# Products of u and delta on VectorE instead of GpSimd in a fused four-layer kernel

## The chip, the core and the metric

The kernel runs on one core of a Trainium2 chip. The core has engines that work side by side, each through its own queue of instructions in order: TensorE (PE in the profile, with its weight loads as PEld), VectorE (DVE), ScalarE (ACT), GpSimd (POOL) and SyncE (SP), which here only issues DMA transfers. They wait for each other through semaphores. GpSimd and VectorE work on SBUF; matmuls write to PSUM, which GpSimd does not use here. The metric is the device time of one execution in microseconds, the median of several runs.

## The reference, cut to what matters

32 images of 96 channels and 32 by 32 points pass four layers, each with a normalisation ahead of it and a residual sum. The change lies in the second, a selective scan in four directions k over the 1024 points, with 16 states n for each channel d:

```
delta = softplus(dts + bias)                       # [k, d, l]
dA = exp(d[..., None] * A)                         # d: delta at one point
h = dA * h + (d * u)[..., None] * Bt[:, :, None, :]
y = einsum('bkdn,bkn->bkd', h, Ct)
```

The product `d * u`, one number for each direction, channel and point, is what the change moves. The first layer is a 3 by 3 convolution with weights mixed per image, the third a maximum with a 1 by 1 convolution and a gelu, the fourth a spectral layer over all images at the end.

## The kernel before

**Tiles.** The 4 directions by 96 channels of an image ("sample") are cut into three blocks j of 128 partitions (4 directions by 32 channels). `delta` and `du` are SBUF tiles of 128 by 3 by 1024 numbers, one third for each block. `du[:, j]` is loaded with u by four DMAs of SP (`load_u`, L268, semaphore `u_in[j]`) and then multiplied in place by `delta[:, j]`; from there on it holds the product.

**Units.** For each block and each of the 16 states there is a unit, 48 in a sample, in two halves of 24: first 8 states of the blocks 0, 1, 2, then the other 8. A unit u consists of
- an input product `state = du[:, j] * bt` (POOL, L783, `inputs`), where `bt` is a row of B spread over partitions by DMA. POOL makes it three units ahead. `state` is a ring of 8 buffers, so it first waits for PE's sum of the unit eight before;
- a decay `exp(delta * A)` into PSUM (ACT, L738, `decays`), in a ring of 2 buffers;
- the scan along the 1024 points (DVE, L965, `scan`), which reads the decay from PSUM and the state from SBUF;
- a weighing by a row of C, `ct`: by POOL for 22 units (the odd ones but 11 and 35; L793, `weigh`), by DVE for the other 26 (L971);
- a sum over the states in PSUM (PE, L505, `sum_states`), two units behind; after each eight ACT evacuates the sum (L674, L676, L677, `evacuate`).

**Steps between the units.** Everything else of a sample (its convolution, normalisations, softplus, the third layer) is cut into named steps that stand between the units. One table, `AT`, gives each step a slot on each engine, two slots to a unit, 96 to a sample. During the units of one sample the engines also do the first steps of the next sample (`pre`), the last steps of the one before (`post`), and the softplus of the third block of the same sample (`late`). For delta ACT makes `abs`, `exp` and `log` (L581, L587, L590), and DVE sums them, `dl0` in slot 78, `dl1` in slot 90, `dl2` in slot 5 of the sample itself (L884, `sum_softplus`). POOL then multiplies: `du0` in slot 80, `du1` in slot 92, `du2` in slot 22 (L798, `times_delta`). At the start, ahead of the loop, all steps of sample 0 run one after the other.

**Queues.** SP's queue is in order too: the load of u's third block (`u2`, slot 81) waits until POOL has made the last input product of the old sample, and the rows of B and C that stand behind it wait with it. A semaphore of each engine (`Steps`) counts its steps, so a waiting engine compares one number.

Of the kernel before, what the change touches and what calls it, by code (L numbers as in the profile page):

```python
# [8 lines left out]
ALU = mybir.AluOpType  # L9
# [53 lines left out]


SOFT = ("ab", "ee", "el")
PRE_V = gn_v(1) + ["pa", "po", "r1", "rr", "cv0", "cv1"] + gn_v(2) + ["s1", "b1", "dl0", "dl1"]
PRE_A = (["su1"] + gn_a(1) + ["xp", "er", "wl", "w0", "w1"] + gn_a(2) + ["xs0", "xs1", "xs2", "xf0", "xf1", "xs3",
         "xt0", "xt1", "xd"] + [f"{s}{j}" for j in range(2) for s in SOFT])
PRE_G = ["du0", "du1"]
PRE_P = ["ga1", "gb1", "r", "w0", "w1", "cv0", "cv1", "ga2", "gb2", "xf0", "xf1", "xt0", "xt1",  # L70
         "dt00", "dt01", "dt10", "dt11"]
LATE_V = ["dl2"]
LATE_A = [f"{s}2" for s in SOFT]
LATE_G = ["du2"]
# [4 lines left out]


SLOTS = 2 * UNITS
AT = {'sync': {'in': 46, 'x3': 56, 'x1': 49, 'u0': 65, 'bc': 74, 'u1': 78, 'u2': 81, 'dt': 71}, 'pe': {'dt20': 0, 'dt21': 1, 'ga1': 4, 'gb1': 8, 'cb0': 9, 'cb1': 11, 'r': 14, 'ga3': 20, 'w0': 19, 'gb3': 22, 'w1': 23, 'cv0': 33, 'l0': 39, 'l1': 43, 'cv1': 48, 'ga4': 49, 'gb4': 51, 'ga2': 54, 'gb2': 55, 'c0': 54, 'c1': 55, 'xf0': 61, 'xf1': 64, 'xt0': 67, 'xt1': 68, 'dt00': 71, 'dt01': 73, 'dt10': 80, 'dt11': 84}, 'act': {'sp20': 3, 'sp21': 4, 'rt1': 8, 'xp': 11, 'er': 14, 'wl': 19, 'w0': 24, 'rt3': 28, 'xw': 33, 'mz0': 34, 'w1': 28, 'mz1': 36, 'ge': 45, 'rt4': 51, 'x4': 54, 'c0': 55, 'rt2': 58, 'c1': 58, 'xs0': 60, 'xs1': 61, 'xs2': 63, 'xf0': 64, 'xf1': 65, 'xs3': 66, 'xt0': 69, 'xt1': 70, 'xd': 73, 'sp00': 79, 'sp01': 81, 'sp10': 88, 'sp11': 90, 'z2': 0, 'z0': 77, 'z1': 82, 'su1': 2, 'sq1': 4, 'sq2': 56, 'sq3': 20, 'sq4': 49}, 'pool': {'du2': 22, 'du0': 80, 'du1': 92}, 'dve': {'nm1': 8, 'cb0': 12, 'cb1': 17, 'wl': 18, 'nm3': 29, 'm0': 36, 'm1': 39, 'cv0': 40, 'x3': 46, 'cv1': 55, 'nm4': 53, 'nm2': 60, 'dl2': 5, 'dl0': 78, 'dl1': 90}}
MIX_PIECES, CONV_PIECES = 3, 5

STEP_SLOTS = {"m0": 2, "m1": 2}
# [22 lines left out]
def layers_0_to_2(nc, NB, a, x3d, x1d, keep):  # L108
# [4 lines left out]
    with ExitStack() as ctx:  # L113
# [6 lines left out]
        def sem(name):  # L120
            return keep.enter_context(nc.semaphore(name))
# [44 lines left out]
        po = sb("po", [C, 1])  # L166
# [26 lines left out]
        prev, prea, preg, prep = (Steps(sem(f"pre_{n}"), s) for n, s in  # L193
                                  (("dve", PRE_V), ("act", PRE_A), ("pool", PRE_G), ("pe", PRE_P)))
        latev, latea, lateg, latep = (Steps(sem(f"late_{n}"), s) for n, s in
                                      (("dve", LATE_V), ("act", LATE_A), ("pool", LATE_G), ("pe", LATE_P)))
# [575 lines left out]
        @block.gpsimd  # L772
        def _(pool):
            def inputs(b, p, u):
                half, j, m = place(u)
                if half == 0 and m == 0:
                    wait_step(pool, preg if j < 2 else lateg, b, f"du{j}")
                if j == 0:
                    wait_spread(pool, b_in, b, half, m)
                lb, lu = before(b, u - STATE_RING)  # L780
                if not first(lb, lu):
                    wait_summed(pool, lb, lu)
                nc.gpsimd.tensor_tensor(state[u % STATE_RING][:, :], du[:, j, :], bt[m][:, :],  # L783
                                        ALU.mult).then_inc(dbu_done, 1)
# [15 lines left out]
            def pre(b, p, s):  # L800
                for j in range(2):
                    if s == AT["pool"][f"du{j}"]:
                        times_delta(preg, prev, b, j)

            def late(b, p, s):
                if s == AT["pool"]["du2"]:
                    times_delta(lateg, latev, b, 2)

            def body(i, p, has_post, has_pre):
                for u in range(UNITS):  # L810
                    if u + INPUT_LEAD < UNITS:
                        inputs(i, p, u + INPUT_LEAD)
                    elif has_pre:
                        inputs(i + 1, 1 - p, u + INPUT_LEAD - UNITS)
                    if u >= WEIGH_LAG:
                        weigh(i, p, u - WEIGH_LAG)
                    elif has_post:
                        weigh(i - 1, 1 - p, u - WEIGH_LAG + UNITS)
                    for s in (2 * u, 2 * u + 1):
                        late(i, p, s)  # L820
                        if has_pre:
                            pre(i + 1, 1 - p, s)

            for s in range(SLOTS):
                pre(0, 0, s)
# [8 lines left out]
        def _(dve):  # L834
# [1037 lines left out]
```

## Time and profile before

| What | Value |
|---|---|
| Median of 3 runs | 5852.83 us (5849.86 to 5857.93) |
| The profiled execution | 5855.58 us, of it 5853.7 us span from the first to the last instruction |
| POOL | 5402.2 us busy, 92% of the span, 2340 instructions |
| DVE | 5131.9 us, 88%, 4064 instructions |
| PE | 5084.6 us, 87%; weight loads 35% beside it |
| ACT | 3321.3 us, 57% |

The loop over the samples runs from about 90 to 5510 us; in the 340 us behind it, the spectral layer, POOL does nothing. The first scan of a sample follows that of the sample before after 169.7 us in the mean, alternately some 168 and 171. Shares over the whole span mix these parts, so the loop is read in stretches of whole samples. An idle time before an instruction is named by what ended it; a wait for two things is put down to the later one.

### The profile page before, as it was taken

To read this page: it belongs to the slowest core of one execution; us is meant where nothing else is said; L and a number is where in the kernel's file an instruction comes from. 1 tells how busy PE (TensorE), PEld (TensorE's weight loads), DVE (VectorE), ACT (ScalarE), POOL (GpSimd) and SP (SyncE) were. 2 spreads that over 40 slices of the span, in tenths; PEclk is the share of its full clock that TensorE was granted. 3 is DMA by queue.
4 is the path that set the end of the run, shared out by engine and by line. 5 is a ranking of instruction groups with operands and counts; after the bars stand their busy time and mean duration, and the time that the engine had idled before them with its cause. 6 is when DMAs were issued, how large, how long until landed. Compare 5 with 4: busy or idle time off the path is not lost. (4 is left out here: it accounts for less than half of the span.)

```text
span 5853.7 us, 54902 instructions
## 1 busy us (share of the span) xinstructions
PE 5084.6 (87%) x11424; PEld 2072.0 (35%) x11424; DVE 5131.9 (88%) x4064; ACT 3321.3 (57%) x3938; POOL 5402.2 (92%) x2340
## 2 busy tenths in 40 slices
PE   5889988888988888898988888888888889888788
PEld 2333333333333333333333333333333333333232
DVE  4899989889998989899998899999888999988794
ACT  3566556656565556656555665655565665555340
POOL 4999999999999999999999999999999999999600
PEclk8999999999999999999999999999999999998996
DMA  4544444455354444544444454444445444454316
GB/s 111 125 121 101 122 122 127 101 122 131 94 127 119 123 107 114 136 101 120 114 123 115 106 136 108 114 117 123 121 103 129 119 102 121 122 127 101 96 39 175
DMA packets 289693, 678.66 MB, mean 116 GB/s; under 512 B 126836, under 2 KB 127380, under 8 KB 287092
## 3 DMA queue, kind: packets, MB, share of 16 engines
q1 hardware_dynamic: 285876, 666.67, 45.6%
q10 hardware_dynamic: 3520, 9.44, 0.5%
q14 instruction: 282, 2.31, 0.2%
q8 instruction: 15, 0.25, 0.0%
HBM read 575.66 MB, written 48.23 MB: 107 GB/s over the span
## 5 line engine op out<-in xcount | busy, mean ns | idle before, releaser
L783 POOL TENSOR_TENSOR state<-du,bt 128x1024 f32<-128x1024 f32 x1536 | 3593.5, 2369 | 28.6 <-PE ypsum L505 28.6
L505 PE MATMUL ypsum<-state,ident 128*128 128x512 f32 x6144 | 3004.8, 629 | 298.1 <-POOL state L793 206.0
L738 ACT ACTIVATE decay<-delta,aneg 128x1024 f32<-128x1024 f32 x1536 | 1694.1, 1109 | 1030.0 <-DVE state L971 793.8
L965 DVE TENSOR_TENSOR_SCAN decay<-decay,state 128x1024 f32<-128x1024 f32 x832 | 1900.0, 2284 | 172.5 <-ACT decay L738 151.4
L505 PEld LDWEIGHTS ypsum<-state,ident 128*128 128x128 f32 x6144 | 1208.3, 202 | 1866.5 <-issue 1515.6
L793 POOL TENSOR_TENSOR state<-state,ct 128x1024 f32<-128x1024 f32 x704 | 1667.6, 2369 | 1.6 <-DVE state L965 1.6
L965 DVE TENSOR_TENSOR_SCAN state<-decay,state 128x1024 f32<-128x1024 f32 x704 | 1605.7, 2281 | 70.8 <-ACT decay L738 70.6
L971 DVE TENSOR_TENSOR state<-decay,ct 128x1024 f32<-128x1024 f32 x832 | 1017.2, 1223 | 136.8 <-DMA ct<-bc_d 70.7
L390 PE MATMUL mm<-xpad,r 96*96 96x512 f32 x1152 | 529.7, 596 | 1.6 <-DVE xr L863 0.9
L500 PE MATMUL ypsum<-yn,ident 128*128 128x512 f32 x384 | 263.4, 823 | 212.3 <-ACT yn L677 209.8
L390 PE MATMUL mm<-yn,selj 128*96 128x512 f32 x768 | 341.6, 594 | 8.1 <-DMA dft<-in_dft 7.2
L390 PE MATMUL mm<-ew,r 128*96 128x432 f32 x768 | 308.2, 532 | 3.6 <-ACT r L614 1.7
L390 PE MATMUL mm<-r,dtw 128*128 128x512 f32 x384 | 222.3, 664 | 101.9 <-DVE delta L884 73.5
L798 POOL TENSOR_TENSOR du<-du,delta 128x1024 f32<-128x1024 f32 x96 | 227.2, 2366 | 81.6 <-DVE delta L884 81.6
L390 PEld LDWEIGHTS mm<-xpad,r 96*96 96x96 f32 x1152 | 183.0, 163 | 274.6 <-issue 257.9
L581 ACT ACTIVATE delta<-mm 128x1024 f32<-128x1024 f32 x96 | 98.3, 1024 | 236.6 <-PE mm L390 236.6
L500 PEld LDWEIGHTS ypsum<-yn,ident 128*128 128x128 f32 x384 | 87.2, 244 | 349.3 <-ACT yn L677 262.8
L884 DVE SCALAR_TENSOR_TENSOR delta<-mm,delta 128x1024 f32<-128x1024 f32 x96 | 117.3, 1222 | 96.7 <-ACT delta L590 96.6
L390 PEld LDWEIGHTS mm<-yn,selj 128*96 128x96 f32 x768 | 125.3, 164 | 212.6 <-issue 187.8
L390 PEld LDWEIGHTS mm<-ew,r 128*96 128x96 f32 x768 | 122.6, 164 | 160.8 <-issue 143.0
L390 PEld LDWEIGHTS mm<-sm,gmean 96*96 96x96 f32 x640 | 89.5, 169 | 253.7 <-issue 216.2
L390 PE MATMUL mm<-sm,gmean 96*96 96x1 f32 x640 | 85.1, 216 | 78.9 <-DVE delta L884 57.8
(189 smaller groups left out, 3232.2 us busy)
## 6 DMA issues: line engine op xcount, KB each, us to landing
bt<-bc_d SPq DMA_DIRECT2D x2048, 128.0 KB, 3.0
ct<-bc_d SPq DMA_DIRECT2D x2048, 128.0 KB, 4.1
du<-r SPq DMA_DIRECT2D x192, 128.0 KB, 2.3
bc_d<-r SPq DMA_DIRECT2D x64, 256.0 KB, 3.0
xin<-in_x SPq DMA_DIRECT2D x33, 384.0 KB, 3.8
du<-xrev SPq DMA_DIRECT2D x96, 128.0 KB, 2.3
du<-xwrap SPq DMA_DIRECT2D x96, 128.0 KB, 2.4
x3d<-x SPq DMA_DIRECT2D x32, 384.0 KB, 3.5
```

The lines of the kernel that those rows point to most:

```text
L390: last = nc.tensor.matmul(out, lhs, rhs, start=(n == 0), stop=(n == len(parts) - 1))
L500: nc.tensor.matmul(ypsum[:, HALF * h:HALF * (h + 1)], ident[:, :], yn[:, j, HALF * h:HALF * (h + 1)], start=True, stop=False, skip_group_c ...
L505: last = nc.tensor.matmul(ypsum[:, HALF * h:HALF * (h + 1)], ident[:, :], state[u % STATE_RING][:, HALF * h:HALF * (h + 1)], start=(m == 0 ...
L581: nc.scalar.activation(delta[:, j, :], mm[:, :], ACT.Abs).then_inc(steps.sem, 1)
L738: nc.scalar.activation(decay[u % DECAY_RING][:, :], delta[:, j, :], ACT.Exp, scale=aneg[:, j, n:n + 1]).then_inc(exp_done, 1)
L783: nc.gpsimd.tensor_tensor(state[u % STATE_RING][:, :], du[:, j, :], bt[m][:, :], ALU.mult).then_inc(dbu_done, 1)
L793: nc.gpsimd.tensor_tensor(h, h, ct[m][:, :], ALU.mult).then_inc(pool_weighed, 1)
L798: nc.gpsimd.tensor_tensor(du[:, j, :], du[:, j, :], delta[:, j, :], ALU.mult).then_inc(steps.sem, 1)
L884: V.scalar_tensor_tensor(delta[:, j, :], mm[:, :], 0.0, delta[:, j, :], ALU.max, ALU.add).then_inc(steps.sem, 1)
L965: V.tensor_tensor_scan(h if pool_weighs(u) else d, d, h, 0.0, ALU.mult, ALU.add).then_inc(scan_done, 1)
L971: V.tensor_tensor(state[u % STATE_RING][:, :], decay[u % DECAY_RING][:, :], ct[m][:, :], ALU.mult).then_inc(dve_weighed, 1)
```

## The change

The product of u and delta goes from POOL to DVE. POOL's steps `du0`, `du1`, `du2` and their two semaphores are taken out; in their place DVE gets steps of the same names in its own lists, so that the semaphores of DVE's steps count them. The table puts `du0` into DVE's slot 82 (behind the scan of unit 41, two units behind `dl0`), `du1` into slot 94 (behind the scan of unit 47, the last of a sample), `du2` into slot 10 (behind the scan of unit 5). POOL's input products now wait for DVE's steps. Nothing else moves in the table.

```diff
-PRE_G = ["du0", "du1"]
-LATE_V = ["dl2"]
+LATE_V = ["dl2", "du2"]
-LATE_G = ["du2"]
 AT = {...
-      'pool': {'du2': 22, 'du0': 80, 'du1': 92},
-      'dve': {... 'dl2': 5, 'dl0': 78, 'dl1': 90}}
+      'dve': {... 'dl2': 5, 'dl0': 78, 'dl1': 90, 'du0': 82, 'du1': 94, 'du2': 10}}
...
                 if half == 0 and m == 0:
-                    wait_step(pool, preg if j < 2 else lateg, b, f"du{j}")
+                    wait_step(pool, prev if j < 2 else latev, b, f"du{j}")
...
-            def times_delta(steps, vsteps, b, j):
-                wait_step(pool, vsteps, b, f"dl{j}")
-                wait(pool, u_in[j], b * 64 + 64)
-                nc.gpsimd.tensor_tensor(du[:, j, :], du[:, j, :], delta[:, j, :], ALU.mult).then_inc(steps.sem, 1)
...
+            def times_delta(steps, b, j):
+
+                wait_step(dve, steps, b, f"dl{j}")
+                wait(dve, u_in[j], b * 64 + 64)
+                V.tensor_tensor(du[:, j, :], du[:, j, :], delta[:, j, :], ALU.mult).then_inc(steps.sem, 1)
```

POOL at the end of sample 0, before (the weighing of unit 43 stands first, `state3`; states and rows of C are numbered by unit modulo 8):

```order
L793 TENSOR_TENSOR state3<-state3,ct3 128x1024
L783 TENSOR_TENSOR state0<-du,bt0 128x1024
L783 TENSOR_TENSOR state1<-du,bt1 128x1024
L793 TENSOR_TENSOR state5<-state5,ct5 128x1024
L798 TENSOR_TENSOR du<-du,delta 128x1024
L783 TENSOR_TENSOR state2<-du,bt2 128x1024
```

The same place on POOL with the change:

```order
L789 TENSOR_TENSOR state3<-state3,ct3 128x1024
L779 TENSOR_TENSOR state0<-du,bt0 128x1024
L779 TENSOR_TENSOR state1<-du,bt1 128x1024
L789 TENSOR_TENSOR state5<-state5,ct5 128x1024
L779 TENSOR_TENSOR state2<-du,bt2 128x1024
```

The product for the second block is gone from between the weighing of unit 45 and the input products of the next sample's units 2 and 3, behind which the weighing of unit 47 stands.

DVE at units 40 to 42 of sample 0, before (L965 is the scan, which is printed as SCALAR_TENSOR_TENSOR here, L971 the weighing):

```order
L965 SCALAR_TENSOR_TENSOR decay0<-decay0,state0 128x1024
L971 TENSOR_TENSOR state0<-decay0,ct0 128x1024
L965 SCALAR_TENSOR_TENSOR state1<-decay1,state1 128x1024
L965 SCALAR_TENSOR_TENSOR decay0<-decay0,state2 128x1024
L971 TENSOR_TENSOR state2<-decay0,ct2 128x1024
```

The same place on DVE with the change (L951 is the scan, L957 the weighing, L866 the product):

```order
L951 SCALAR_TENSOR_TENSOR decay0<-decay0,state0 128x1024
L957 TENSOR_TENSOR state0<-decay0,ct0 128x1024
L951 SCALAR_TENSOR_TENSOR state1<-decay1,state1 128x1024
L866 TENSOR_TENSOR du<-du,delta 128x1024
L951 SCALAR_TENSOR_TENSOR decay0<-decay0,state2 128x1024
L957 TENSOR_TENSOR state2<-decay0,ct2 128x1024
```

The product stands behind the scan of unit 41, whose state POOL weighs. The other two stand in the same way behind the scans of units 47 and 5, which POOL weighs too.

## Rows read from the trace of the kernel before

**Rows 1.** Stretch of two samples: length, PE, PEld, DVE, ACT, POOL busy (count), clock, DMA.
```profile
2461.90:2802.40 340.50, 300.46 (x687) 123.56 (x688) 307.87 (x236) 202.24 (x238) 339.65 (x148) 0.94 0.48 119
```

**Rows 2.** Page, costliest groups: count, busy us, mean ns, idle before, its releaser.
```profile
L971 DVE TENSOR_TENSOR state<-decay,ct 128x1024 f32<-128x1024 f32 x832 | 1017.2, 1223 | 136.8 <-DMA ct<-bc_d 70.7
...
L798 POOL TENSOR_TENSOR du<-du,delta 128x1024 f32<-128x1024 f32 x96 | 227.2, 2366 | 81.6 <-DVE delta L884 81.6
```

**Rows 3.** Waits of POOL in the two samples: total us, times, longest.
```profile
POOL state L783 <- PE ypsum L505: 0.9, 2, 0.6
```

**Rows 4.** Timeline of DVE, change of samples: start, us, instruction, idle before and releaser.
```profile
2465.85 1.23 DVE L971 TENSOR_TENSOR state<-decay,ct 128x1024 f32<-128x1024 f32 x1 [1.65 <-DMA ct<-bc_d]
...
2470.41 2.30 DVE L965 TENSOR_TENSOR_SCAN decay<-decay,state 128x1024 f32<-128x1024 f32 x1 [1.14 <-ACT decay L738]
...
2474.74 1.22 DVE L971 TENSOR_TENSOR state<-decay,ct 128x1024 f32<-128x1024 f32 x1 [2.03 <-DMA ct<-bc_d]
...
2480.48 2.30 DVE L965 TENSOR_TENSOR_SCAN decay<-decay,state 128x1024 f32<-128x1024 f32 x1 [1.19 <-ACT decay L738]
...
2484.05 0.21 DVE L871 TENSOR_SCALAR sm<-mm,sm 96x1 f32<-96x1 f32 x1 [1.26 <-ACT sm L566]
...
2619.91 2.30 DVE L965 TENSOR_TENSOR_SCAN decay<-decay,state 128x1024 f32<-128x1024 f32 x1 [0.67 <-ACT decay L738]
...
2640.10 2.30 DVE L965 TENSOR_TENSOR_SCAN decay<-decay,state 128x1024 f32<-128x1024 f32 x1 [0.81 <-ACT decay L738]
2643.66 1.23 DVE L971 TENSOR_TENSOR state<-decay,ct 128x1024 f32<-128x1024 f32 x1 [1.26 <-DMA ct<-bc_d]
...
2650.03 2.30 DVE L965 TENSOR_TENSOR_SCAN decay<-decay,state 128x1024 f32<-128x1024 f32 x1 [1.82 <-ACT decay L738]
2653.71 0.21 DVE L871 TENSOR_SCALAR sm<-mm,sm 96x1 f32<-96x1 f32 x1 [1.37 <-ACT sm L566]
```

**Rows 5.** Timeline: last scan of the sample, ACT's magnitude, last weighing, its sum, evacuation.
```profile
2630.37 2.28 DVE L965 TENSOR_TENSOR_SCAN state<-decay,state 128x1024 f32<-128x1024 f32 x1
...
2638.03 1.02 ACT L581 ACTIVATE delta<-mm 128x1024 f32<-128x1024 f32 x1 [2.81 <-PE mm L390]
...
2639.39 2.36 POOL L793 TENSOR_TENSOR state<-state,ct 128x1024 f32<-128x1024 f32 x1
...
2641.81 3.64 PE L505 MATMUL ypsum<-state,ident 128*128 128x512 f32 x4 [3.81 <-POOL state L793]
...
2645.48 1.02 ACT L676 ACTIVATE yn<-ypsum 64x1024 f32<-64x1024 f32 x1 [1.42 <-PE ypsum L505]
```

**Rows 6.** Timeline: POOL's last two input products of the sample, SP's next issue.
```profile
2618.36 4.66 POOL L783 TENSOR_TENSOR state<-du,bt 128x1024 f32<-128x1024 f32 x2
...
2623.11 0.52 SPq L274 DMA_DIRECT2D du<-r  x1
```

**Rows 7.** Timeline of DVE, the other waits of a sample, and one instruction behind.
```profile
2500.50 2.29 DVE L965 TENSOR_TENSOR_SCAN state<-decay,state 128x1024 f32<-128x1024 f32 x1 [1.58 <-ACT decay L738]
...
2552.70 2.30 DVE L965 TENSOR_TENSOR_SCAN decay<-decay,state 128x1024 f32<-128x1024 f32 x1 [0.71 <-ACT decay L738]
...
2570.04 2.29 DVE L965 TENSOR_TENSOR_SCAN state<-decay,state 128x1024 f32<-128x1024 f32 x1 [0.77 <-ACT decay L738]
...
2580.09 2.30 DVE L965 TENSOR_TENSOR_SCAN decay<-decay,state 128x1024 f32<-128x1024 f32 x1 [0.98 <-ACT decay L738]
...
2606.57 1.23 DVE L884 SCALAR_TENSOR_TENSOR delta<-mm,delta 128x1024 f32<-128x1024 f32 x1 [2.16 <-ACT delta L590]
2607.71 2.29 DVE L965 TENSOR_TENSOR_SCAN decay<-decay,state 128x1024 f32<-128x1024 f32 x1
```

**Rows 8.** Groups by line and shape, last layer: two inputs in SBUF, POOL idle.
```profile
L1602 DVE TENSOR_TENSOR tmpc<-tmpc,ph 128x512 f32<-128x512 f32 x8 | 5.5, 693 | 0.3
```

**Rows 9.** Timeline: scan of unit 41, POOL's two input products and weighing of unit 41.
```profile
2611.24 2.28 DVE L965 TENSOR_TENSOR_SCAN state<-decay,state 128x1024 f32<-128x1024 f32 x1
...
2611.43 4.67 POOL L783 TENSOR_TENSOR state<-du,bt 128x1024 f32<-128x1024 f32 x2
...
2616.05 2.35 POOL L793 TENSOR_TENSOR state<-state,ct 128x1024 f32<-128x1024 f32 x1
```

More of the change, by code:

```diff
@@ L65 @@
 SOFT = ("ab", "ee", "el")
-PRE_V = gn_v(1) + ["pa", "po", "r1", "rr", "cv0", "cv1"] + gn_v(2) + ["s1", "b1", "dl0", "dl1"]
+PRE_V = gn_v(1) + ["pa", "po", "r1", "rr", "cv0", "cv1"] + gn_v(2) + ["s1", "b1", "dl0", "du0", "dl1", "du1"]
 PRE_A = (["su1"] + gn_a(1) + ["xp", "er", "wl", "w0", "w1"] + gn_a(2) + ["xs0", "xs1", "xs2", "xf0", "xf1", "xs3",
          "xt0", "xt1", "xd"] + [f"{s}{j}" for j in range(2) for s in SOFT])
-PRE_G = ["du0", "du1"]
 PRE_P = ["ga1", "gb1", "r", "w0", "w1", "cv0", "cv1", "ga2", "gb2", "xf0", "xf1", "xt0", "xt1",
          "dt00", "dt01", "dt10", "dt11"]
-LATE_V = ["dl2"]
+LATE_V = ["dl2", "du2"]
 LATE_A = [f"{s}2" for s in SOFT]
-LATE_G = ["du2"]
 LATE_P = ["dt20", "dt21"]
@@ L81 @@
 SLOTS = 2 * UNITS
-AT = {'sync': {'in': 46, 'x3': 56, 'x1': 49, 'u0': 65, 'bc': 74, 'u1': 78, 'u2': 81, 'dt': 71}, 'pe': {'dt20': 0, 'dt21': 1, 'ga1': 4, 'gb1': 8, 'cb0': 9, 'cb1': 11, 'r': 14, 'ga3': 20, 'w0': 19, 'gb3': 22, 'w1': 23, 'cv0': 33, 'l0': 39, 'l1': 43, 'cv1': 48, 'ga4': 49, 'gb4': 51, 'ga2': 54, 'gb2': 55, 'c0': 54, 'c1': 55, 'xf0': 61, 'xf1': 64, 'xt0': 67, 'xt1': 68, 'dt00': 71, 'dt01': 73, 'dt10': 80, 'dt11': 84}, 'act': {'sp20': 3, 'sp21': 4, 'rt1': 8, 'xp': 11, 'er': 14, 'wl': 19, 'w0': 24, 'rt3': 28, 'xw': 33, 'mz0': 34, 'w1': 28, 'mz1': 36, 'ge': 45, 'rt4': 51, 'x4': 54, 'c0': 55, 'rt2': 58, 'c1': 58, 'xs0': 60, 'xs1': 61, 'xs2': 63, 'xf0': 64, 'xf1': 65, 'xs3': 66, 'xt0': 69, 'xt1': 70, 'xd': 73, 'sp00': 79, 'sp01': 81, 'sp10': 88, 'sp11': 90, 'z2': 0, 'z0': 77, 'z1': 82, 'su1': 2, 'sq1': 4, 'sq2': 56, 'sq3': 20, 'sq4': 49}, 'pool': {'du2': 22, 'du0': 80, 'du1': 92}, 'dve': {'nm1': 8, 'cb0': 12, 'cb1': 17, 'wl': 18, 'nm3': 29, 'm0': 36, 'm1': 39, 'cv0': 40, 'x3': 46, 'cv1': 55, 'nm4': 53, 'nm2': 60, 'dl2': 5, 'dl0': 78, 'dl1': 90}}
+AT = {'sync': {'in': 46, 'x3': 56, 'x1': 49, 'u0': 65, 'bc': 74, 'u1': 78, 'u2': 81, 'dt': 71}, 'pe': {'dt20': 0, 'dt21': 1, 'ga1': 4, 'gb1': 8, 'cb0': 9, 'cb1': 11, 'r': 14, 'ga3': 20, 'w0': 19, 'gb3': 22, 'w1': 23, 'cv0': 33, 'l0': 39, 'l1': 43, 'cv1': 48, 'ga4': 49, 'gb4': 51, 'ga2': 54, 'gb2': 55, 'c0': 54, 'c1': 55, 'xf0': 61, 'xf1': 64, 'xt0': 67, 'xt1': 68, 'dt00': 71, 'dt01': 73, 'dt10': 80, 'dt11': 84}, 'act': {'sp20': 3, 'sp21': 4, 'rt1': 8, 'xp': 11, 'er': 14, 'wl': 19, 'w0': 24, 'rt3': 28, 'xw': 33, 'mz0': 34, 'w1': 28, 'mz1': 36, 'ge': 45, 'rt4': 51, 'x4': 54, 'c0': 55, 'rt2': 58, 'c1': 58, 'xs0': 60, 'xs1': 61, 'xs2': 63, 'xf0': 64, 'xf1': 65, 'xs3': 66, 'xt0': 69, 'xt1': 70, 'xd': 73, 'sp00': 79, 'sp01': 81, 'sp10': 88, 'sp11': 90, 'z2': 0, 'z0': 77, 'z1': 82, 'su1': 2, 'sq1': 4, 'sq2': 56, 'sq3': 20, 'sq4': 49}, 'dve': {'nm1': 8, 'cb0': 12, 'cb1': 17, 'wl': 18, 'nm3': 29, 'm0': 36, 'm1': 39, 'cv0': 40, 'x3': 46, 'cv1': 55, 'nm4': 53, 'nm2': 60, 'dl2': 5, 'dl0': 78, 'dl1': 90, 'du0': 82, 'du1': 94, 'du2': 10}}
 MIX_PIECES, CONV_PIECES = 3, 5
@@ L192, in layers_0_to_2 @@
         sum_done, y_out = sem("sum_done"), sem("y_out")
[L193 to L196, printed above, removed]
+        prev, prea, prep = (Steps(sem(f"pre_{n}"), s) for n, s in (("dve", PRE_V), ("act", PRE_A), ("pe", PRE_P)))
+        latev, latea, latep = (Steps(sem(f"late_{n}"), s) for n, s in (("dve", LATE_V), ("act", LATE_A), ("pe", LATE_P)))
         pov, poa, pop = (Steps(sem(f"post_{n}"), s) for n, s in
@@ L793, in weigh @@
                 nc.gpsimd.tensor_tensor(h, h, ct[m][:, :], ALU.mult).then_inc(pool_weighed, 1)
-            def times_delta(steps, vsteps, b, j):
-                wait_step(pool, vsteps, b, f"dl{j}")
-                wait(pool, u_in[j], b * 64 + 64)
-                nc.gpsimd.tensor_tensor(du[:, j, :], du[:, j, :], delta[:, j, :], ALU.mult).then_inc(steps.sem, 1)
[L800 to L807, printed above, removed]
             def body(i, p, has_post, has_pre):
@@ L818, in body @@
                         weigh(i - 1, 1 - p, u - WEIGH_LAG + UNITS)
[L819 to L825, printed above, removed]
             for u in range(INPUT_LEAD):
@@ L914, in pre @@
                         sum_softplus(prev, prea, b, j)
+                    if s == at[f"du{j}"]:
+                        times_delta(prev, b, j)
             def late(b, p, s):
@@ L918, in late @@
                     sum_softplus(latev, latea, b, 2)
+                if s == AT["dve"]["du2"]:
+                    times_delta(latev, b, 2)
             def post(b, p, s):
```

## The prediction

> **What bounds the kernel now.** I read the windows first, over two whole samples in the steady part of the loop [rows 1]: of 340.5 us POOL is at work 339.65, DVE 307.87, PE 300.46 and ACT 202.24. The two samples hold 48 input products, 22 weighings and 3 products of u and delta each on POOL. So POOL is the bound by its share, and the waits confirm it: in those 340.5 us it waited 0.9 us in all, for PE [rows 3]. The page gives the prices [rows 2]: a product of u and delta takes POOL 2366 ns, where DVE's own multiplication of the same size takes 1223 ns. The page's 81.6 us of idle time ahead of the products are a trap: they lie almost wholly at the start of the program, where POOL waits for the first delta; there it will wait for the product instead, so I count nothing for them.
>
> If POOL were the only thing in the way, taking three of 73 instructions from it would give 3 times 2.30 us (339.65 over 148) a sample. But DVE is 90% busy and in order, so the next question is what DVE's 10% of idle time are. The timeline of DVE shows them in two kinds.
>
> The first kind stands around the change of samples [rows 4]: ten waits, 1.65 + 1.14 + 2.03 + 1.19 + 1.26 + 0.67 in and after the first sample's opening and 0.81 + 1.26 + 1.82 + 1.37 in the next, together 13.2 us in two samples, **6.6 us a sample**. Their chain leads back to POOL [rows 5]: the last weighing of a sample stands on POOL behind the product for the second block and only starts at 2639.39, 6.7 us after its scan (2630.37, 2.28 us long) ended; PE sits 3.81 us until it is done, ACT evacuates after that sum at 2645.48, and the decay behind the evacuation holds DVE's scan at 2650.03 for 1.82. A second path goes by the DMA queue [rows 6]: SP may reload the third block of u only after POOL's last input product of the old sample, which ends at 2623.02; SP issues at 2623.11 and works off what had piled up, and DVE's weighings at 2474.74 and 2643.66 wait for their row of C.
>
> The second kind [rows 7] has nothing of POOL in it: 1.58, 0.71, 0.77, 0.98 and 2.16 us, 6.2 us a sample, each for a decay or a logarithm that ACT makes behind work that DVE or PE released just before. These stay.
>
> **What the change does, part by part.**
> POOL loses three instructions of 2.30 us a sample, 6.9 us; it then needs 70 times 2.30, 161 us of some 170, and is no longer the bound.
>
> The 6.6 us of DVE's waits at the change of samples shrink. du1 no longer stands ahead of the last weighing, du0 no longer ahead of the last input products that SP waits for, and DVE itself comes later to the places where it waited, by what it now does more. I take all 6.6 as gone; the bound on the other side is that half stay, since PE works through a backlog of sums there and ACT has its own queue. What is late next is DVE itself.
>
> DVE gains three products a sample. Each has its two inputs in SBUF. Alone, such an operation costs what others cost: at 512 columns 693 ns in the last layer, where POOL does nothing [rows 8], so at 1024 it is the 1223 ns of [rows 2]. In a full queue an operation of that length moves the next by 1.14 us, as from 2606.57 to 2607.71 [rows 7]. That is the lower end, **1.14 us**. No row shows such an operation of DVE beside a busy POOL: in the loop each large DVE operation has one input in PSUM. If the two engines can't read their pairs at once, the product waits for the rest of POOL's instruction, at most 2.37 us, which gives 3.51 as upper end; a gain has no mechanism. POOL could be held up too, by 1.22 each, 3.7 a sample; that fits into the time it has won, so it costs nothing.
>
> Between those ends I go place by place. du0 stands behind the scan of unit 41, and POOL's next weighing waits for the same scan. Before, that scan ran from 2611.24 to 2613.52 and the weighing started at 2616.05, behind POOL's own du0 and two input products [rows 9]; without du0's 2.3 us POOL is there at 2613.7, after DVE has started its product. So du0 costs 1.14. du1 and du2 meet POOL anywhere in an instruction; I take half of one, 1.14 + 1.18 = 2.32 each. Sum: 1.14 + 2.32 + 2.32 = **5.8 us a sample**.
>
> A page bears on this point. The Trainium skill (SBUF — State Buffer, section "SBUF: two separate sides") says that DVE and GpSimd share a pair of ports as a lock for the whole of an instruction, that a DVE operation with two SBUF inputs takes part in it, and that the one which starts first keeps the other out. By that rule the lower end, 5754 us below, would hardly come true; no run here shows it yet.
>
> The waits themselves are covered: u's third block, the last to be loaded, is issued at 2623.11 [rows 6], some 30 us ahead of its product, and delta is summed two to three units ahead. Behind du0 on DVE stand scan and weighing of unit 42, on which ACT's decays wait; behind du1 the next sample's first scan; behind du2 the sum that frees the bank in which PE collects the second half of the old sample. That last one can leave PE idle for a moment, which I count at nothing since DVE isn't held there for it now. POOL's input products now wait for DVE's product: du0 is made four units ahead of its first use on POOL, du1 six and du2 eight.
>
> **The sum.** 5.8 − 6.6 = −0.8 us a sample; 31 steps from sample to sample make −25 us. The profiled execution took 5855.6 us (span 5853.7), 2.8 above the median of 5852.8: 5855.6 − 25 − 2.8 = **5828 us**.
>
> **Rivals.**
> 1. *The product runs undisturbed.* 3 times 1.14 = 3.4 against 6.6: −3.2 us a sample, −99 us, 5754 us. For it: the price in [rows 8]. Against it: that row has an idle POOL beside it, and no row has both at work.
> 2. *Slower: DVE queues behind POOL.* POOL's instructions lie end to end, so a product that comes in the middle of one waits it out, and the wait falls on DVE, the new bound. It decides from a mean price of 2.2 us a product, where 6.6 is used up. With a full wait at du1 and du2 (3.51 each) and none at du0: 8.2, +1.6 a sample, +48 us: 5901 us. With all three: 10.5, +3.9, +122 us: 5975. For it: POOL is still busy 161 of some 170 us, so a free moment is rare. Against it: POOL now has moments of waiting, most of all behind the scans that the products follow.
> 3. *The change doesn't free the change of samples.* PE's backlog and ACT's queue hold DVE as before, only half of the 6.6 goes. At the forecast's price +2.5 a sample, +77 us, 5930; at the lowest price +0.1, no change, 5857. For it: ahead of the decay that DVE's scan at 2640.10 waits for stands ACT's magnitude at 2638.03, which waits 2.81 us for PE and not for POOL [rows 5]. Against: that chain is fixed in time while DVE comes later by du0 and du1.
>
> **How the numbers follow.** About 0.2%, 12 us, is what a measurement of this kernel tells from no change: 5841 and 5865 are the borders. Forecast (5795 to 5865): 0.36, of it 0.26 faster, 0.09 the same, 0.01 slower. Rival 1: 0.28, faster but for 0.01. Rival 2: 0.24, of it 0.02 faster, 0.02 the same, 0.20 slower. Rival 3: 0.12, of it 0.02 faster, 0.02 the same, 0.08 slower. Together 0.57 faster, 0.14 the same, 0.29 slower. Both signs hold weight, so the range takes in rival 1 with a little below it, and rival 2 up to a third of the way between its two prices: 5740 to 5925. What is left out, mostly three full waits, is under 2 in 10.
>
> **What would show it.** POOL's share falls from 99.8% to about 95% in the loop and it shows waits for DVE's scans. The group of the product on DVE tells its price directly: a mean near 1.22 us is rival 1, one near 2 with a spread from place to place the forecast, one over 2.4 rival 2. The waits of [rows 4] should be gone and those of [rows 7] still there; if those of [rows 4] stand, it is rival 3. A mean of POOL's instructions over the 2366 of [rows 2] would show that it is held up. The prediction is wrong if the price of the products and the vanished waits come out other than as 5.8 and 6.6, or if the PE clock falls in a stretch where it was full.

## The result and the profile after

The changed kernel takes **5925.0 us** (median of 4 runs, 5913.7 to 5930.8) against 5851.5 for the kernel before: 1.0121 times as long, 95% interval 1.0103 to 1.0140. The forecast was 5828 with a range up to 5925. The direction was wrong, and the time stands at the very end of the range. The profiled execution has a span of 5929.0 us, 75.3 more than the one before. The mean granted clock of TensorE is 0.933, before 0.931, so the mean clock does not explain the difference.

First a stretch of two samples, 340.89 us long (columns as in [rows 1]):

```profile
2326.43:2667.32 340.89, 298.94 (x685) 123.14 (x684) 315.55 (x240) 202.54 (x238) 329.73 (x141) 0.95 0.46 117
```

POOL's waits in it (in us, times, longest), which answer to [rows 3]:

```profile
POOL state L779 <- PE ypsum L501: 10.0, 10, 2.0
POOL state L789 <- DVE state L951: 1.1, 2, 0.8
```

POOL now works 97% of the stretch and waits 11.1 us, where it had waited 0.9. It is no longer what everything stands behind. Yet these two samples last as long as two before, although no long product (shown below) falls into them. The costliest groups, to be held against [rows 2]:

```profile
L779 POOL TENSOR_TENSOR state<-du,bt 128x1024 f32<-128x1024 f32 x1536 | 3621.2, 2378 | 239.5 <-PE ypsum L501 163.4
...
L789 POOL TENSOR_TENSOR state<-state,ct 128x1024 f32<-128x1024 f32 x704 | 1710.4, 2430 | 82.1 <-DVE state L951 81.4
...
L957 DVE TENSOR_TENSOR state<-decay,ct 128x1024 f32<-128x1024 f32 x832 | 1016.8, 1222 | 78.5 <-DMA ct<-bc_d 9.0
...
L866 DVE TENSOR_TENSOR du<-du,delta 128x1024 f32<-128x1024 f32 x96 | 214.2, 2231 | 0.1
```

A product costs DVE 2231 ns, and not 1223 as the weighing beside it does. The mean hides the shape. One line by itself (shortest, median, longest, in ns):

```profile
L866 DVE TENSOR_TENSOR du<-du,delta x96: 1193/1426/10482, 75.2 to 5454.5; 128x1024 f32<-128x1024 f32 x96
```

Half of them are under 1.43 us and the longest takes 10.48. Sorted out of the trace: 8 of the 96 take 8.3 to 10.5 us, 75.3 us together, one `du0` and seven `du2`; the other 88 take 1.58 in the mean. The timeline around one of the long ones, POOL and DVE (start, us):

```profile
791.62 4.67 POOL L779 TENSOR_TENSOR state<-du,bt 128x1024 f32<-128x1024 f32 x2
792.30 2.27 DVE L951 TENSOR_TENSOR_SCAN state<-decay,state 128x1024 f32<-128x1024 f32 x1
...
794.49 9.77 DVE L866 TENSOR_TENSOR du<-du,delta 128x1024 f32<-128x1024 f32 x1
796.26 2.33 POOL L789 TENSOR_TENSOR state<-state,ct 128x1024 f32<-128x1024 f32 x1
798.56 4.62 POOL L779 TENSOR_TENSOR state<-du,bt 128x1024 f32<-128x1024 f32 x2
```

The product comes at 794.49 in the middle of an input product that ends at 796.29. It is not its turn then; I call this passed over. POOL makes a weighing and two more input products, each at its usual length, and ends at 803.18. The product ends 1.08 us later, at 804.26. POOL stopped there only because it needed a scan, and the scans stood on DVE behind the product.

PE stood still meanwhile, as what it needs came from DVE. Twelve of its matmuls ahead of the stop and twelve behind it:

```profile
791.03 5.31 PE L386 MATMUL mm<-yn,selj 128*96 128x512 f32 x12
...
807.12 7.33 PE L386 MATMUL mm<-yn,selj 128*96 128x512 f32 x12 [9.06 <-DVE x L839]
```

The granted clock was 1.00 from 792 to 798 us, and 0.50 from 804 to 810, behind the idle time: the lower of its two levels, 1.2 GHz instead of 2.4. In the kernel before it was 1.00 in this part of each of the samples 1 to 30 (24 to 44 us behind the first scan). So the fall of the clock that I had named as a sign of being wrong did show, at the long `du2`.

Where the product does get its turn at the next boundary, it ends 1.08 us behind POOL's instruction, and POOL's own next one takes 3.3 us instead of 2.36; there are 87 such POOL instructions over 2.9 us, none before.

The waits of DVE in two samples, before (the stretch of [rows 1]) and after, grouped by who ended them:

```profile
DVE decay L965 <- ACT decay L738: 9.7, 10, 1.8
DVE state L971 <- DMA ct<-bc_d: 4.9, 3, 2.0
DVE state L965 <- ACT decay L738: 4.7, 4, 1.6
DVE delta L884 <- ACT delta L590: 4.3, 2, 2.2
DVE sm L871 <- ACT sm L566: 2.6, 2, 1.4
```

```profile
DVE decay L951 <- ACT decay L734: 5.6, 6, 1.2
DVE sm L847 <- ACT sm L562: 4.6, 2, 2.4
DVE delta L860 <- ACT delta L586: 4.3, 2, 2.2
DVE state L951 <- ACT decay L734: 3.9, 4, 1.2
DVE state L957 <- DMA ct<-bc_d: 0.8, 1, 0.8
```

With the rows under 1 us it is 27.0 before and 20.0 after: 3.5 us a sample are gone, about half of the 6.6. The ten waits of [rows 4] alone went from 13.2 to 7.2 in the two samples. What stands of them is, for one sample, the row of C once, unit 4's decay and the first normalisation:

```profile
2335.28 1.22 DVE L957 TENSOR_TENSOR state<-decay,ct 128x1024 f32<-128x1024 f32 x1 [0.84 <-DMA ct<-bc_d]
...
2340.68 2.30 DVE L951 TENSOR_TENSOR_SCAN decay<-decay,state 128x1024 f32<-128x1024 f32 x1 [0.85 <-ACT decay L734]
2345.14 0.21 DVE L847 TENSOR_SCALAR sm<-mm,sm 96x1 f32<-96x1 f32 x1 [2.17 <-ACT sm L562]
```

PE shows what ends the longest of them now (L386 with `gmean` are the two products of the normalisation, L501 the sums over the states):

```profile
2337.69 0.48 PE L386 MATMUL mm<-sm,gmean 96*96 96x1 f32 x2 [5.07 <-DVE delta L860]
2338.03 6.47 PE L501 MATMUL ypsum<-state,ident 128*128 128x512 f32 x8
2344.33 0.25 PE L386 MATMUL mm<-sm,gmean 96*96 96x1 f32 x2
```

PE stands 5.07 us until DVE itself has summed delta of the third block (`dl2`), and eight sums stand ahead of the second product, for which ACT and then DVE wait. Over the samples 3 to 29 (of 0 to 31), PE's waits for states that POOL weighs fell from 5.5 to 3.5 us a sample, and its waits for DVE's sums of delta rose from 3.5 to 6.2.

**Where the 75 us lie.** From the first scan of a sample to that of the next it took 169.69 us in the mean before and takes 172.49 now: +2.80 over 31 steps, +86.7 us. The eight steps with a long product take 178.1, the other 23 take 170.52. So some 61 us are the eight long products and 26 the rest; outside the loop 11 us are gained. A long step is 7.6 us longer than another, a long product 7.8 us longer than the mean of the other 88, so the lower clock behind it adds nothing that shows.

### The profile page after: what moved, and what is told of

It reads as the page before. It is cut to its first block and busy times, and to the rows that moved or that the text cites. A ratio compares the mean times of both kernels' runs of the same rounds, so it can differ in the third digit from the quotient of the medians.

```text
span 5929.0 us, 54962 instructions
## 1 busy us (share of the span) xinstructions
PE 5065.9 (85%) x11424; PEld 2067.2 (35%) x11424; DVE 5337.8 (90%) x4160; ACT 3327.2 (56%) x3938; POOL 5273.0 (89%) x2244
## 5 line engine op out<-in xcount | busy, mean ns | idle before, releaser
L501 PE MATMUL ypsum<-state,ident 128*128 128x512 f32 x6144 | 2957.5, 622 | 227.7 <-POOL state L789 143.2
L951 DVE TENSOR_TENSOR_SCAN decay<-decay,state 128x1024 f32<-128x1024 f32 x832 | 1899.6, 2283 | 89.6 <-ACT decay L734 84.6
L501 PEld LDWEIGHTS ypsum<-state,ident 128*128 128x128 f32 x6144 | 1197.7, 200 | 1772.6 <-issue 1511.9
L789 POOL TENSOR_TENSOR state<-state,ct 128x1024 f32<-128x1024 f32 x704 | 1710.4, 2430 | 82.1 <-DVE state L951 81.4
L951 DVE TENSOR_TENSOR_SCAN state<-decay,state 128x1024 f32<-128x1024 f32 x704 | 1605.2, 2280 | 75.4 <-ACT decay L734 72.4
L957 DVE TENSOR_TENSOR state<-decay,ct 128x1024 f32<-128x1024 f32 x832 | 1016.8, 1222 | 78.5 <-DMA ct<-bc_d 9.0
L386 PE MATMUL mm<-xpad,r 96*96 96x512 f32 x1152 | 529.6, 596 | 1.6 <-DVE xr L839 0.9
L496 PE MATMUL ypsum<-yn,ident 128*128 128x512 f32 x384 | 280.8, 873 | 243.9 <-ACT yn L673 241.4
L386 PE MATMUL mm<-yn,selj 128*96 128x512 f32 x768 | 363.7, 625 | 87.4 <-DVE x L839 81.5
L386 PE MATMUL mm<-ew,r 128*96 128x432 f32 x768 | 307.7, 531 | 3.9 <-ACT r L610 1.7
L386 PE MATMUL mm<-r,dtw 128*128 128x512 f32 x384 | 211.2, 634 | 82.1 <-DVE delta L860 76.3
L386 PEld LDWEIGHTS mm<-xpad,r 96*96 96x96 f32 x1152 | 183.7, 164 | 276.6 <-issue 261.9
L386 PEld LDWEIGHTS mm<-yn,selj 128*96 128x96 f32 x768 | 129.1, 172 | 315.0 <-issue 195.7
L386 PE MATMUL mm<-sm,gmean 96*96 96x1 f32 x640 | 87.9, 220 | 157.6 <-DVE delta L860 136.8
L866 DVE TENSOR_TENSOR du<-du,delta 128x1024 f32<-128x1024 f32 x96 | 214.2, 2231 | 0.1
L386 PEld LDWEIGHTS mm<-sm,gmean 96*96 96x96 f32 x640 | 91.4, 173 | 316.1 <-DVE delta L860 150.4
L386 PEld LDWEIGHTS mm<-ew,r 128*96 128x96 f32 x768 | 122.4, 164 | 160.8 <-issue 144.8
```

The source lines that it names most:

```text
L386: last = nc.tensor.matmul(out, lhs, rhs, start=(n == 0), stop=(n == len(parts) - 1))
L496: nc.tensor.matmul(ypsum[:, HALF * h:HALF * (h + 1)], ident[:, :], yn[:, j, HALF * h:HALF * (h + 1)], start=True, stop=False, skip_group_c ...
L501: last = nc.tensor.matmul(ypsum[:, HALF * h:HALF * (h + 1)], ident[:, :], state[u % STATE_RING][:, HALF * h:HALF * (h + 1)], start=(m == 0 ...
L866: V.tensor_tensor(du[:, j, :], du[:, j, :], delta[:, j, :], ALU.mult).then_inc(steps.sem, 1)
L951: V.tensor_tensor_scan(h if pool_weighs(u) else d, d, h, 0.0, ALU.mult, ALU.add).then_inc(scan_done, 1)
L957: V.tensor_tensor(state[u % STATE_RING][:, :], decay[u % DECAY_RING][:, :], ct[m][:, :], ALU.mult).then_inc(dve_weighed, 1)
```

## The experiments

Of the theories, **T1** of the first set was: the products meet POOL's instructions, and the loss is the turns that DVE does not get; its rival, Theory 2, says that DVE is simply the bound, whatever the products meet. Ratios are to the kernel before on the same chip in the same set, 5851 to 5863 us.

**Making POOL stop for the product.** `e1_yield`: the weighings that follow each product's scan wait for the product.

```diff
...
+                if u == 5:
+                    wait_step(pool, latev, b, "du2")
+                if u in (41, 47) and has_next:
+                    wait_step(pool, prev, b + 1, "du0" if u == 41 else "du1")
```

> The changed kernel, with one wait more in each of three places: POOL's weighings of units 41, 47 and 5 wait for DVE's product (du0, du1, du2) that stands right behind the scan they wait for anyway. Theory 1 (turns): in the changed kernel a product that comes while POOL runs an instruction waits for its end and mostly goes next, but 8 of 96 times POOL's next instruction went first and the product waited 8 to 10.5 us, until POOL had nothing left that it could start. With POOL held at these places there is no next instruction to go first: no product over 3.6 us, the 8 long ones (75 us together) fall to some 1.5 each, 5855 to 5870 us. Theory 2 (DVE is simply the bound, the long products lie beside other waits): POOL waits more and nothing is won, 5920 or above.

5870.7 us, 1.0011 (1.0002 to 1.0021). Its product line:

```profile
L870 DVE TENSOR_TENSOR du<-du,delta x96: 1195/1476/3547, 74.8 to 5392.5; 128x1024 f32<-128x1024 f32 x96
```

None is over 3.55 us any more, and the time lies just above the range of T1. Waits added to POOL, and nothing taken away, give back 1.10 of the 1.21%. In the loop the step from sample to sample is 170.50 us instead of 172.49: 61.6 of the 86.7 us. The long products are the larger part of the loss, as the account of the steps says.

**The third product back on POOL.** `e3_du2_pool`: only `du0` and `du1` go to DVE.

```diff
-LATE_V = ["dl2", "du2"]
+LATE_V = ["dl2"]
+LATE_G = ["du2"]
...
+                    if 2 * u == 22:
+                        wait_step(pool, latev, i, "dl2")
+                        wait(pool, u_in[2], i * 64 + 64)
+                        nc.gpsimd.tensor_tensor(du[:, 2, :], du[:, 2, :], delta[:, 2, :], ALU.mult).then_inc(lateg.sem, 1)
...
```

> The changed kernel with the product of the third block back on POOL, where it stood before; du0 and du1 stay on DVE. Theory 1 (turns): 7 of the 8 long products were du2, so at most one or two are left and DVE has 1.2 us less a sample, while POOL has 2.3 more and stays under the period: 5925 less 7 times 8 less 31 times about 0.5, some 5835 to 5865 us. Theory 2 (DVE is simply the bound at 1.2 us a product): 5925 less 31 times 1.2, about 5885, and with POOL near its limit again rather 5890 to 5920.

5828.9 us, 0.9941 (0.9919 to 0.9964): 0.6% faster than the kernel before, and a little under the range that I expected. One of 64 products is long, in the first sample.

**The same product with and without the meeting.** `e5_early_sbuf` and `e6_early_psum` put the products right behind the sums, with the bank of PE freed by the product; they differ in the last two lines, e6's alone, by which one operand comes from PSUM (there it is another number than delta).

```diff
-... 'du0': 82, 'du1': 94, 'du2': 10}}
+... 'du0': 78, 'du1': 90, 'du2': 5}}
...
-                    [(vsteps, f"dl{j}")])
+                    [(vsteps, f"du{j}")])
...
-                V.tensor_tensor(du[:, j, :], du[:, j, :], delta[:, j, :], ALU.mult)
+                V.tensor_tensor(du[:, j, :], mm[:, :], du[:, j, :], ALU.mult)
```

> The changed kernel with each product right behind its sum (slots 78, 90 and 5 on DVE instead of 82, 94 and 10), operands in SBUF as they were; PE's next use of the bank waits for the product instead of the sum. It is the twin of the run with the operand in PSUM. Theory 1 (turns): products between 1.2 and 3.5 us with some long ones of 8 us and more, mean over 1.5; 5870 to 5940 us. Theory 2: mean near 1.22 here, 5850 to 5900, the same as its twin.

> The twin: the same slots and waits, but the product takes its second operand from PSUM. That is the sum before the softplus, so this kernel multiplies u by another number than delta; it tells the time of an operation with one input in SBUF. Theory 1 (turns): every product 1.22 us, none long, POOL's instructions all near 2.36 and none of 3.3; 20 to 90 us below its twin. Theory 2: the same time as its twin within 10 us.

e5: 5994.0 us, 1.0215 (1.0191 to 1.0238). e6: 5918.3, 1.0092 (1.0071 to 1.0113). Their product lines, e5 first:

```profile
L866 DVE TENSOR_TENSOR du<-du,delta x96: 1224/2322/9365, 76.4 to 5523.8; 128x1024 f32<-128x1024 f32 x96
```

```profile
L866 DVE TENSOR_TENSOR du<-mm,du x96: 1223/1224/1226, 75.1 to 5433.8; 128x1024 f32<-128x1024 f32 x96
```

With one operand in PSUM every product takes 1.22 us and no POOL instruction more than 2.41. With both in SBUF 94 of 96 are longer. That is the meeting by itself, and it costs 75.7 us in this place. But e6 is still 0.9% over the kernel before: in these slots even undisturbed products cost more than the freed POOL gives. How much of that is their 1.22 us each and how much the place is not separated; PE waits 9.3 us a sample for the products there (samples 3 to 29), where it waits 6.2 for the sums of delta in the changed kernel. I had expected e5 no slower than 5940.

**No product at all.** What is a freed POOL worth? `e4_no_product` leaves the multiplication out on all engines.

```diff
-... "dl0", "du0", "dl1", "du1"]
+... "dl0", "dl1"]
...
-                    wait_step(pool, prev if j < 2 else latev, b, f"du{j}")
+                    wait_step(pool, prev if j < 2 else latev, b, f"dl{j}")
+                    wait(pool, u_in[j], b * 64 + 64)
...
```

> No engine makes the products: du stays u, so the multiplication by delta is left out of the computation; GpSimd's first input product of a block waits for the softplus sum and for u instead. GpSimd has its 190 instructions of a sample as in the changed kernel, VectorE those of the kernel before. It weighs what a freed GpSimd alone is worth, without VectorE's price and without any turn taking. T1 (freeing GpSimd takes about half of the 6.6 us of waits around the change of samples, the rest hangs on ScalarE's and TensorE's order): 5700 to 5760 us (the changed kernel less its 214 us of products gives 5711, the kernel before less 3.5 us in each of 31 samples gives 5743), and VectorE still waits about 3 us around each change of samples. T2 (the prediction: all of the 6.6 us was GpSimd's lateness): 5630 to 5665 us, and these waits are gone.

5808.4 us, 0.9901 (0.9886 to 0.9916). Both theories missed it, T1 by 48 us and the prediction's by 143. (POOL makes 70 instructions a sample there, not 190 as I had written.) Two samples of it, and DVE's waits in them:

```profile
2444.30:2779.91 335.61, 294.68 (x687) 121.97 (x686) 307.41 (x235) 202.20 (x238) 325.23 (x141) 0.95 0.47 119
```

```profile
DVE decay L948 <- ACT decay L734: 6.1, 7, 1.0
DVE state L948 <- ACT decay L734: 4.7, 4, 1.6
DVE delta L861 <- ACT delta L586: 4.3, 2, 2.2
DVE state L954 <- DMA ct<-bc_d: 3.7, 2, 2.2
DVE sm L848 <- ACT sm L562: 2.6, 2, 1.7
```

With the last row, 1.3 for POOL, that is 22.7 us against 27.0, but this pair flatters it: over the samples 3 to 29 DVE's waits are 13.15 us a sample before, 12.04 here and 9.60 in the changed kernel. Take 7 us of work from POOL in each sample and give it to nobody, and the step from sample to sample falls by 1.10 us in the mean (168.59), as these waits do, and the program by 46 us of span. With the rest of the table as it stands, the gain from taking the products off POOL can hardly be more than this 1%.

PE's waits suggest why. One of them in this stretch:

```profile
2625.97 0.45 PE L386 MATMUL mm<-sm,gmean 96*96 96x1 f32 x2 [6.24 <-DVE delta L861]
```

Over the same samples PE waits 2.0 us a sample for POOL's states, where it waited 5.5 in the kernel before, and 7.0 for DVE's sums of delta, where it waited 3.5. What POOL gives back, PE then waits for `dl2`, which DVE makes in its own order.

**The third product alone.** `e9_du2_only`: `du2` on DVE in slot 10, as in the changed kernel, the other two on POOL as before.

```diff
-LATE_V = ["dl2"]
+LATE_V = ["dl2", "du2"]
-LATE_G = ["du2"]
...
+                if s == AT["dve"]["du2"]:
+                    wait_step(dve, latev, b, "dl2")
+                    wait(dve, u_in[2], b * 64 + 64)
+                    V.tensor_tensor(du[:, 2, :], du[:, 2, :], delta[:, 2, :], ALU.mult).then_inc(latev.sem, 1)
```

> One part alone: only the third product on VectorE (slot 10, as in the changed kernel), the first two on GpSimd as in the kernel before. T1 (the third product is the one that GpSimd's row passes over; it carries the loss): some products of 8 to 10 us, mean of the third product 2.4 to 3.5 us, 5865 to 5925 us. T2 (the three products are alike, the loss is the sum of their prices): none or one over 8 us, 5835 to 5860 us.

6208.7 us, 1.0586 (1.0570 to 1.0602): a third of the change costs nearly five times as much as the whole. The product line, and one of them:

```profile
L915 DVE TENSOR_TENSOR du<-du,delta x32: 8951/9734/13761, 112.9 to 5733.9; 128x1024 f32<-128x1024 f32 x32
```

```profile
1013.82 9.73 DVE L915 TENSOR_TENSOR du<-du,delta 128x1024 f32<-128x1024 f32 x1
```

All 32 are passed over. T1 had the kind right and the number far too low. What differs from the changed kernel is POOL: with two products left to it, it has made 27 instructions without a pause in 29 of 32 cases when `du2` comes (12, 25 and 58 in the others). In the changed kernel I then sorted the 57 products that came inside a POOL instruction, at least 0.15 us ahead of its end, by the length of POOL's unbroken row: of 37 behind a row of up to 7, none was passed over; of 20 behind a row of 13 or more, 8 were.

**Turns by themselves.** `e7_turns` and `e10_long_runs` put rows of POOL products ahead of the first sample, on tiles set to one, and let DVE bring products of its own; the program behind them is the changed kernel. Each ran once, and only their traces are read. Of e7's lines and, behind the dots, e10's (`k` runs over the list) the core:

```diff
+                dve.wait_ge(turn_p, RUN * phase + 2)
+                for n in range(3):
+                    V.tensor_tensor(state[5][:, :], decay[0][:, :] if phase == 2 else state[3][:, :], state[4][:, :],
+                                    ALU.mult).then_inc(turn_d, 1)
...
+        RUN, ARRIVE = 32, (2, 14, 26) * 3
+                dve.wait_ge(turn_p, RUN * phase + k)
```

> Ahead of the first sample, on tiles set to one: three phases, in each of which GpSimd makes 8 products of 128x1024 back to back and VectorE, once GpSimd has ended 2 of them, makes 3 products of its own. Phase 1: GpSimd's instructions without waits, VectorE's operands both in SBUF. Phase 2: each of GpSimd's instructions has a wait that was met long before. Phase 3: as phase 1, one of VectorE's operands in PSUM. T1 (the next instruction of a GpSimd that never stops goes ahead of a waiting VectorE): in phases 1 and 2 VectorE's first product ends about 1.1 us behind GpSimd's last, some 12 to 15 us after it came, and GpSimd's instructions stay at 2.35. T2 (each boundary gives VectorE its turn): each product ends 1.1 us behind the GpSimd instruction during which it came, GpSimd's next takes 3.3 to 3.5. In both, phase 3 shows products of 1.22 us and GpSimd at 2.35. The program itself then runs as the changed kernel.

> Ahead of the first sample, as e7_turns, but GpSimd makes rows of 32 products back to back (eight output tiles in turn, each instruction waiting for the one eight before it), and VectorE brings one product with both operands in SBUF once 2, 14 or 26 of them have ended: in phases 1 to 3 right behind a wait, in phases 4 to 6 right behind a scan, in phases 7 to 9 behind a product with a PSUM operand and a scan. T1 (a product is passed over where GpSimd has run long without a pause, as in the changed kernel, where no product behind a row of up to 7 instructions lost its turn and 8 of 20 behind a row of 13 or more did): products that come behind 14 and 26 take 14 to 43 us, those behind 2 take at most 3.5. T2 (the length of the row is not it): all nine take at most 3.5 us. The program itself then runs as the changed kernel.

e7: T2 holds in these short rows. DVE's two kinds, and the POOL instructions that met the first:

```profile
L854 DVE TENSOR_TENSOR state<-state x6: 3244/3244/3274, 21.3 to 49.5; 128x1024 f32<-128x1024 f32 x6
L854 DVE TENSOR_TENSOR state<-decay,state x3: 1224/1225/1225, 64.6 to 67.1; 128x1024 f32<-128x1024 f32 x3
```

```profile
L811 POOL TENSOR_TENSOR yn<-state x9: 2340/3315/3319, 23.4 to 71.3; 128x1024 f32<-128x1024 f32 x9
```

Each product with both operands in SBUF takes 3.24, each POOL instruction between them 3.32 instead of 2.34: the two alternate. That POOL doesn't pause is not enough to pass DVE over, and a met wait ahead of each of its instructions changes nothing. e10 settles it; DVE's products in phases 1 to 9, in order:

```profile
21.36 3.15 DVE L860 TENSOR_TENSOR state<-state 128x1024 f32<-128x1024 f32 x1
123.71 3.15 DVE L860 TENSOR_TENSOR state<-state 128x1024 f32<-128x1024 f32 x1
226.05 14.63 DVE L860 TENSOR_TENSOR state<-state 128x1024 f32<-128x1024 f32 x1
...
247.83 3.37 DVE L860 TENSOR_TENSOR state<-state 128x1024 f32<-128x1024 f32 x1
...
350.18 40.11 DVE L860 TENSOR_TENSOR state<-state 128x1024 f32<-128x1024 f32 x1
...
452.56 12.55 DVE L860 TENSOR_TENSOR state<-state 128x1024 f32<-128x1024 f32 x1
...
473.39 2.24 DVE L860 TENSOR_TENSOR state<-state 128x1024 f32<-128x1024 f32 x1
...
575.75 38.98 DVE L860 TENSOR_TENSOR state<-state 128x1024 f32<-128x1024 f32 x1
...
678.13 11.43 DVE L860 TENSOR_TENSOR state<-state 128x1024 f32<-128x1024 f32 x1
```

Early in a row of 32 (phases 1, 4 and 7) DVE gets its turn. In its middle it waited 40.1 and 39.0 us, late in it 14.6, 12.6 and 11.4: always to the end of POOL's row. One of the six later ones (phase 2) still got its turn. So how long POOL has run without a pause makes the difference, and not what DVE did just before. e5 agrees: of its 92 products that met POOL behind rows of up to 10 none was passed over. It is no sharp border: in the loop of this last program 2 of 42 products behind short rows were passed over too. What exactly tips the turn is open.

**The best of both.** `e8_du2_pool_yield` is e3 with POOL's two weighings waiting for `du0` and `du1`, as in e1.

> As e3_du2_pool (third product on GpSimd, behind its weighing in the row of unit 11; the other two on VectorE), and GpSimd's weighings of units 41 and 47 wait for the first and the second product, so that VectorE is never passed over by a row of GpSimd's instructions. T1 (the two products that VectorE keeps cost little but for the turns): no product over 4 us, 5805 to 5830 us. T2 (the waits that this adds hold GpSimd up just ahead of the change of samples, where its lateness sets the end): 5835 to 5870 us, above e3_du2_pool's 5829.

5828.5 us, 0.9935 (0.9921 to 0.9948), no product over 3.26 us, as T1 said. It is the equal of e3, which had only one long product to lose. Both beat both kernels; of the 54 us that e4 shows to be there, they take some 34.

**ScalarE's order.** Most of DVE's waits that stayed in e4 are for ScalarE. `e11_mag_later` (e3) and `e12_before_mag_later` (the kernel before) move the magnitude of the third block, which waits for PE, behind a decay.

```diff
-... 'act': {... 'z2': 0,
+... 'act': {... 'z2': 2,
```

> e3_du2_pool with ScalarE's magnitude of the third block moved from slot 0 to slot 2: the decay of unit 2 goes ahead of it instead of behind it. T1 (with GpSimd freed, the waits of VectorE around the change of samples hang on ScalarE's queue, whose head waits 4 to 5 us for TensorE's dt while the decay of unit 2 stands behind it): VectorE's wait for the decay of unit 2 goes, 5790 to 5820 us. T2 (they hang on GpSimd's order, in which the last weighing stands behind two input products): 5822 to 5840 us, as e3_du2_pool's 5829.

> The kernel before with that same move alone (magnitude of the third block from slot 0 to slot 2), GpSimd making all three products. T1 (GpSimd, without a pause in the kernel before, sets the period there, whatever ScalarE's order is): within 0.2% of the kernel before, with the wait for the decay of unit 2 gone and as much wait come up elsewhere. T2 (the kernel before already hung on ScalarE's queue there, and GpSimd was only just in time): 20 to 45 us under the kernel before.

e11: 5880.7 us, 1.0031 (1.0020 to 1.0043), so 52 us slower than e3: neither theory. The largest changes of DVE's waits in two samples, e3 and then e11:

```profile
DVE decay L955 <- ACT decay L736: 5.1, 6, 1.0
...
DVE sm L853 <- ACT sm L564: 3.1, 2, 2.0
```

```profile
DVE decay L955 <- ACT decay L736: 5.3, 6, 1.0
DVE sm L853 <- ACT sm L564: 5.2, 2, 2.7
```

In e3 the wait for unit 2's decay was no longer there to be won, since DVE comes later; the normalisation behind the magnitude pays instead. e12: 5875.7 us, 1.0019 (1.0010 to 1.0028), at the edge of T1's 0.2%: in a stretch of 340 us (1000 to 1340) DVE's waits for decays that write back to PSUM fall from 9.1 to 5.4 us, those for C's rows rise from 5.7 to 8.6 and those for `delta` from 4.3 to 6.3. The order of ScalarE's steps is thus tight in this place. Which single step sets the waits that e4 keeps was not settled by a run; the traces point to PE's wait for `dl2`, whose slot no run moved.

## Why the prediction was wrong, point by point

**POOL is the bound before, and not after: right, but by a small margin.** Its waits went from 0.9 to 11.1 us in two samples (for PE's sums, 10.0, more than for DVE's scans, 1.1); I had said about 95% of the loop, it is 97%. By e4 the next bound stands only 1.10 us a sample behind.

**"I take all 6.6 as gone": the step that failed first.** 3.5 a sample went in the changed kernel. The reason I gave, POOL's lateness, carries still less: with the products made by nobody, DVE's waits over the loop fell by 1.1 a sample and the step from sample to sample by 1.10 in the mean, not 6.6. The chain in [rows 5] was read as a cause because its last release came from POOL. But when POOL's release came earlier, PE waited for DVE's own sum of delta instead (3.5 us a sample before, 6.2 after, 7.0 in e4), and the normalisation behind it held DVE longer than before (2.6 us in two samples before, 4.6 after). The other part of the 3.5 came from DVE itself, which arrives later by its products; e4, without them, keeps 3.7 us of waits for C's rows where the changed kernel has 0.8.

Rival 3, to which I gave 0.12, comes nearest: half of the 6.6 stays, and its 5930 lies 5 us from the measured time. That it comes so near is partly luck. The evidence that I had named for it was ACT's wait for PE ahead of the magnitude, and this wait fell (14.0 us in two samples before, 7.4 after).

**The price of the products, 5.8 a sample: mis-sized, and of another shape.** It is 214.2 us over 32 samples, 6.7. `du0` took 1.82 (forecast 1.14), `du1` 1.62 and `du2` 3.26 (2.32 each). My upper end, 3.51, assumed that a product waits for one instruction of POOL at most. Eight waited for the ends of four or five. Leave them out and the price is 1.58 a product, 4.7 a sample, below the forecast. Rival 2 had its point of decision at a mean of 2.2 us; 2.23 was measured, by a mechanism that it did not have; and with only 3.5 of the 6.6 gone, a mean of about 1.2 us would have used them up. Put into the forecast's sum, 6.7 − 3.5 is +3.2 a sample, where the step grew by 2.80.

**"POOL could be held up too, it costs nothing": not shown by itself.** POOL's instruction behind a product grew by 1.0 us, 87 times; the twins e5 and e6 price that and DVE's delay together.

**The waits of [rows 7] stay: right.** In the same two samples DVE's waits for delta stand at 4.3 in both traces; those for the decays that write to `state` at 4.7 and 3.9.

**The sum.** With e4 between the two kernels it can be told in steps, over 31 samples: freeing POOL −34 us; products in the 23 ordinary steps and their share in the others +60 (170.52 less 168.59 each); the eight long ones +61. That is +87 in the loop; 11 come back at its ends.

**Who meets whom.** In e7 a product with two SBUF operands takes 3.24 us and POOL's instruction beside it 3.32; with one operand in PSUM they take 1.22 and 2.34. The Trainium skill (SBUF — State Buffer, section "SBUF: two separate sides") says that the pair of ports is held for a whole instruction and the other engine blocks; these traces agree, and by that rule the lower end of the price was out for a product that meets POOL, as 57 of the 96 did in the changed kernel. The prediction gave that price, rival 1, a chance of 0.28, which was too much; and e6, where no product is disturbed, is 0.9% slower all the same.

## What to carry to other kernels

Before counting the time that a relieved engine gives back, ask of each wait in its chain what would end it next; a run with the work left out, as e4, tells the most that can be won with the order as it stands, and costs one edit. An operation of DVE with both operands in SBUF should not be set beside a POOL that works in long unbroken rows: give it an operand in PSUM, or let POOL's next instruction wait for it. Read the shortest, the median and the longest of a new instruction before its mean.

## What the runs showed of the hardware that I had not expected

A product of DVE with both operands in SBUF can be passed over by POOL not for one instruction but for the rest of its row: 8.3 to 10.5 us in the changed kernel, where POOL ran dry for want of DVE's scans, and up to 40.1 us where it had 32 instructions to make. In e7 and e10, behind up to 3 instructions of an unbroken row, it got its turn at the next boundary (3.4 us at most); behind 14 and more it was passed over in five of six cases in e10, and in e9 in all 32 cases, 29 of them behind rows of 27.
